# First attention of a four-part model on eight cores: order of the first maxima, their rows, the second pair's loads and the masks

## The edit

The masks are built by GpSimd in the projections' stage, in a part of the same tiles that nothing else uses there, and the casts of the masks go from VectorE to GpSimd. TensorE no longer waits for them at the stage's head; what VectorE still built there, `collapse`, is built ahead of the first W. The step list begins with the 8 X of unit 0 and 2 of unit 1, then R of unit 0, then the other 14 X of unit 1; R of unit 1 follows S of the first key block. In the first steps (s up to 8) the X are brought 2 steps ahead of need in place of 5. SyncE issues the second pair's loads behind the rows of unit 1 in place of ahead of all rows.

```diff
@@ NarrowSteps
         steps, late = [], {}
-        done, turned, before = 0, 0, 0
+        steps += maxima[:until[0] + 2] + [("R", 0)] + maxima[until[0] + 2:until[1]]
+        done, turned, before = until[1], 1, until[1]
         for s in range(len(double) + self.LAG + 2):
-            near = [until[k] for k, at in enumerate(first) if at <= s + self.LEAD]
+            near = [until[k] for k, at in enumerate(first) if at <= s + (self.LEAD if s > 2 * NQ else 2)]
...
-                while turned < len(self.units) and (until[turned] <= settled or turned == k):
+                while s and turned < len(self.units) and (until[turned] <= settled or turned == k):
...
                 for j in (2 * jj, 2 * jj + 1):
+                    if s == 0 and j == 1:
+                        steps.append(("R", 1))
+                        turned = 2
                     steps += new[:1] + [("H", k, j)] + new[1:2] + [("S", k, j)]
@@ attention, SyncE
                 ops.load(sp, 0, NQ - 1)
-                ops.load(sp, 1)
                 for step in plan.steps:
                     if step[0] == "R":
                         max_rows(step[1])
+                        if step[1] == 1:
+                            ops.load(sp, 1)
@@ projections, GpSimd (the same lines leave the attention's GpSimd list; its tensor_copy were VectorE's)
                 ops.clear(pool, s_clear)
+                pool.wait_ge(s_clear, 4)
+                late, ahead = ops.masks(sh)
+                for n in range(3):
+                    pool.memset(ahead[:, n, :], 0.0).then_inc(s_ones, 1)
+                pool.wait_ge(s_ones, 3)
+                for n, shift in enumerate((0, P // 2, -P // 2)):
+                    pool.affine_select(out=ahead[:, n, :], in_=ahead[:, n, :], compare_op=ALU.is_ge, fill=MASKED,
+                                       base=-shift, pattern=[[1, P]], channel_multiplier=-1).then_inc(s_ones, 1)
+                pool.wait_ge(s_ones, 6)
+                half = P // 2
+                pool.tensor_copy(late[:, 0, :], ahead[:, 0, :]).then_inc(s_ones, 1)
+                pool.wait_ge(s_ones, 7)
+                pool.tensor_copy(late[0:half, 1, :], ahead[0:half, 1, :]).then_inc(s_ones, 1)
+                pool.wait_ge(s_ones, 8)
+                pool.tensor_copy(late[half:P, 1, :], ahead[half:P, 2, :])
@@ attention, TensorE
-                pe.wait_ge(s_masks, 1)
                 for step in plan.steps:
...
                     elif kind == "W":
...
+                        if k == 0:
+                            pe.wait_ge(s_masks, 1)
@@ attention, VectorE
-                dve.wait_ge(s_ones, 6)
-                half = P // 2
-                dve.tensor_copy(late[:, 0, :], ahead[:, 0, :])
-                dve.tensor_copy(late[0:half, 1, :], ahead[0:half, 1, :])
-                dve.tensor_copy(late[half:P, 1, :], ahead[half:P, 2, :]).then_inc(s_masks, 1)
-                for h in range(2):
-                    dve.tensor_reduce(collapse[:, h * VC:(h + 1) * VC], ...)
                 for step in plan.steps:
                     kind = step[0]
+                    if step == ("W", 0):
+                        for h in range(2):
+                            m = dve.tensor_reduce(collapse[:, h * VC:(h + 1) * VC], ...)
+                        m.then_inc(s_masks, 1)
```

More of the change, by code:

```diff
@@ L241, in clear, with masks @@
                 pool.memset(t[:].rearrange("p r t -> p (r t)")[late].bitcast(F32), value).then_inc(signal, 1)
+    def masks(self, sh):
+        late = sh.x_own[:].rearrange("p s d -> p (s d)")[:, D + P:D + 2 * P].bitcast(BF16).rearrange(
+            "p (r q) -> p r q", r=2)
+        ahead = sh.Y[:, 3 * NB // 4:7 * NB // 8, :].rearrange("p b d -> p (b d)")[:, 0:3 * P].rearrange(
+            "p (n q) -> p n q", n=3)
+        return late, ahead
     def side(self, t, h, extra=0):
@@ L330, in first_projections @@
         s_load, s_late, s_wh, s_wl, s_clear = (sem(n) for n in ("load", "late", "wh", "wl", "clear"))
-        s_tile, s_high, s_low, s_rows, s_out = (sem(n) for n in ("tile", "high", "low", "rows", "out"))
+        s_tile, s_high, s_low, s_rows, s_out, s_ones = (sem(n) for n in ("tile", "high", "low", "rows", "out", "ones"))
         qkv, rest = slice(0, 3 * D), slice(3 * D, 4 * D)
@@ L533, in narrow_attention @@
         rows = sh.oL[0:2 * BQ].rearrange("p c q -> p (c q)").rearrange("p (r x q) -> p r x q", r=2, x=2)
[L534 to L537, removed]
+        pieces, negmax, inv, collapse = carve(sh.x_own[:].rearrange("p s d -> p (s d)"), (2, 2, BQ, NQ),
+                                              (2, 2 * BQ), (BQ, 2), (2 * VC,))
+        late, _ = ops.masks(sh)
         M = ctx.enter_context(nc.psum_tensor("n_M", [P, RING, TQ], F32))
@@ L596, in values @@
                         "p b (h c) -> p b h c", h=2)).then_inc(s_vp, 1)
[L598 to L604, removed]
                 pool.memset(vp.rearrange("p r b h c -> p (r b h c)"), 0.0).then_inc(s_ones, 1)
-                pool.wait_ge(s_ones, 7)
+                pool.wait_ge(s_ones, 1)
                 for r in range(2):
@@ L609, in _ @@
                 z.then_inc(s_ones, 1)
-                pool.wait_ge(s_ones, 8)
+                pool.wait_ge(s_ones, 2)
                 values(0)
@@ L744, in _ @@
             def _(dve):
-                dve.wait_ge(s_ones, 6)
-                half = P // 2
-                dve.tensor_copy(late[:, 0, :], ahead[:, 0, :])
-                dve.tensor_copy(late[0:half, 1, :], ahead[0:half, 1, :])
-                dve.tensor_copy(late[half:P, 1, :], ahead[half:P, 2, :]).then_inc(s_masks, 1)
-                for h in range(2):
-                    dve.tensor_reduce(collapse[:, h * VC:(h + 1) * VC], sh.ident[:, 2 * h * 32:2 * (h + 1) * 32].rearrange(
-                        "p (g c) -> p c g", g=2)[:, 0:VC, :], AX.X, ALU.add)
                 for step in plan.steps:
                     kind = step[0]
+                    if step == ("W", 0):
+                        for h in range(2):
+                            m = dve.tensor_reduce(collapse[:, h * VC:(h + 1) * VC], sh.ident[
+                                :, 2 * h * 32:2 * (h + 1) * 32].rearrange("p (g c) -> p c g", g=2)[:, 0:VC, :], AX.X, ALU.add)
+                        m.then_inc(s_masks, 1)
                     if kind in ("X", "R", "W"):
```

## The computation

```python
x = x + _layernorm(_L0_attn_ref(_layernorm(x), w_project, w_out))
# _L0_attn_ref, s = 2048, D = 256, 16 heads of 16
qkv = einsum('bsd,od->bso', x, w_project)           # q, k, v: [b, 16, s, 16]
att = einsum('bhqd,bhkd->bhqk', q, k) / sqrt(16)
att = where(triu(ones((s, s)), k=1), -1e9, att)
att = softmax(att, axis=-1)
out = einsum('bhqk,bhkd->bhqd', att, v)
...                                                  # FFN, second attention, experts
```

## Baseline

| | |
|---|---|
| time, median of 3 runs (lowest to highest) | 1242.21 us (1238.38 to 1245.42) |
| the profiled execution's own time | 1236.67 us |
| its span, slowest core | 1234.7 us (cores 1223.8 to 1234.7) |
| PE, DVE, ACT, POOL busy | 88%, 62%, 52%, 21% |
| PEclk in the slices of 62 to 93 and 93 to 123 us | 5 and 6 tenths (of 40 slices, most show 9) |
| VectorE's maxima (L764), 640 of them | 348.0 us, mean 602 ns |
| TensorE's X (L653), 640 of them | 240.3 us, mean 453 ns |

### Its profile

One profiled execution on the slowest core, in us unless ns is written; L12 is line 12 of the kernel. 1 busy time (PEld: TensorE's weight loads), 2 busy tenths in 40 slices (PEclk: granted clock), 3 DMA queues, 4 the chain that ended last, 5 costly groups with the idle time before them and its releaser, 6 DMA issues. The chain is left out here.

```text
span 1234.7 us, 20983 instructions; the slowest of 8 cores (1223.8 to 1234.7 us)
## 1 busy us (share of the span) xinstructions
PE 1087.9 (88%) x7528; PEld 789.4 (64%) x7528; DVE 768.9 (62%) x1739; ACT 646.4 (52%) x1031; POOL 256.7 (21%) x372
## 2 busy tenths in 40 slices
PE   5858999999998999995899997799999999985897
PEld 4633444444443434433788887688888898875797
DVE  4457788878888787843345653655555555543597
ACT  4512667666666666674445543435453545343575
POOL 4010011212212122114203332422312231200100
PEclk9956999999999999997899998799999999996799
DMA  3150041404040404002001000201001101002780
GB/s 107 35 64 1 11 52 23 57 19 52 19 53 19 62 10 53 2 2 73 1 1 36 1 1 1 60 1 35 19 17 36 35 1 35 19 1 69 241 259 9
DMA packets 27265, 49.11 MB, mean 40 GB/s; under 512 B 4891, under 2 KB 20957, under 8 KB 25053
## 3 DMA queue, kind: packets, MB, share of 16 engines
q1 hardware_dynamic: 27165, 47.78, 18.0%
HBM read 34.59 MB, written 0.33 MB: 28 GB/s over the span
## 5 line engine op out<-in xcount | busy, mean ns | idle before, releaser
L764 DVE TENSOR_REDUCE x_own<-n_M 128x1 f32<-128x512 f32 (+3 forms) x640 | 348.0, 602 | 57.6 <-PE n_M L653 51.7
L653 PE MATMUL n_M<-keys,queries 62*128 62x512 f32 (+2 forms) x640 | 240.3, 453 | 42.5 <-DVE x_own L764 27.6
L678 PE MATMUL n_S<-queries,keys 64*128 64x512 f32 (+2 forms) x640 | 229.7, 441 | 14.3 <-DMA queries<-oL 12.1
L653 PEld LDWEIGHTS n_M<-keys,queries 62*128 62x128 f32 x640 | 114.2, 194 | 181.5 <-DVE x_own L764 142.6
L734 ACT ACTIVATE N<-n_S 128x1024 f32<-128x1024 f32 (+3 forms) x160 | 141.2, 897 | 73.1 <-PE n_S L678 71.3
L734 ACT ACTIVATE X<-n_S 128x1024 f32<-128x1024 f32 (+3 forms) x160 | 140.5, 900 | 72.0 <-PE n_S L678 70.1
L678 PEld LDWEIGHTS n_S<-queries,keys 64*128 64x128 f32 x640 | 105.2, 187 | 27.1 <-DMA queries<-oL 12.9
L1513 ACT CAST w_ptH<-w_TR 128x512 fp32r<-128x512 f32 x80 | 46.9, 586 | 106.3 <-PE w_TR L1429 106.3
L1446 PE MATMUL w_O<-w_rowsH,w_ptH 128*128 128x256 f32 x320 | 96.9, 303 | 3.5 <-DVE w_ptL L1627 2.8
L1376 PE MATMUL w_S<-xH,w_reach 128*128 128x512 f32 x256 | 90.0, 403 | 2.1 <-DVE w_reach L1579 1.4
L1446 PE MATMUL w_O<-w_rowsH,w_ptL 128*128 128x256 f32 x320 | 91.1, 285 | 0.0
(11 more groups left out here) (278 smaller groups left out, 2512.9 us busy)
## 6 DMA issues: line engine op xcount, KB each, us to landing
e_wS<-in_expert_weights SPq DMA_DIRECT2D x4, 1920.0 KB, 22.6
X<-in_L_attn_x SPq DMA_DIRECT2D x8, 512.0 KB, 8.4
e_wS<-in_expert_weights SPq DMA_DIRECT2D x2, 1536.0 KB, 12.5
e_gate<-gates SPq DMA_DIRECT2D x4, 704.0 KB, 19.5
queries<-oL SPq DMA_DIRECT2D x128, 2.0 KB
mask_own<-in_L_gate_up SPq DMA_DIRECT2D x8, 256.0 KB, 3.0
keys<-xH SPq DMA_DIRECT2D x16, 128.0 KB, 4.6
queries<-xH SPq DMA_DIRECT2D x16, 128.0 KB, 5.4
```

The costliest lines, as they stand in the source:

```text
L653: m = pe.matmul(out[:, 0:max(width, 2 * P)], ops.side(queries, h)[:, p % 2, i * P:(i + 1) * P], ops.side(keys, h)[:, p % 2, c * TQ:c * TQ ...
L678: m = pe.matmul(S[:, n % 2, h, at:TQ], ops.side(keys, h, 2)[:, p % 2, j * P:(j + 1) * P], ops.side(queries, h, 2)[:, p % 2, qi * TQ + at:( ...
L764: dve.tensor_reduce(pieces[:, k % 2, h, i % BQ, c:c + 1], src[:, 0:width], AX.X, ALU.max)\
```

## Measured

The kernel now needs 1.6% less time.

The changed kernel takes 1221.44 us (median of 4 runs, 1219.07 to 1224.37) against 1242.28 us before; the ratio is 0.9837, 95% interval 0.9809 to 0.9865, so 16.8 to 23.7 us are gone. In some executions of these kernels the cores of one die show a lower granted clock and the time is longer (1288.91 us for one kernel whose other executions took 1232 to 1234); these are left out of the ratios. The profiled execution took 1221.80 us, its span is 1220.0 us (before: 1236.67 and 1234.7), so the two traces differ by less than the medians do: 14.7 us in span.

A forecast was written before the change was run, and what follows sets the result against it. The list was taken as TensorE-bound, shifting as a whole. Three waits go, 3.5 + 8.3 + 3.8 = 15.6 us, and 2.5 us come back, so 13 us off: 1229 us, range 1221 to 1238.

The forecast's parts named there:

- Three waits go, 15.6 us: At the first attention's start, TensorE's waits for masks and for both units' rows go: 3.5, 8.3 and 3.8 us.
- What made the 8.3 us: Before unit 0's first score product: rows, behind SyncE's second-pair loads, would land at 74.3 us, removing the 8.3 us wait.
- The shorter lead gives back 2.5 us: Units 2 and 3, maxima turned one step ahead, each wait 1 to 1.5 us for rows; 2.5 us in all.
- Nothing counted for the clock: TensorE's clock, at half in 95 to 100 us where VectorE sets the pace, was credited with no gain.

## Review

### Why the prediction had the mechanism right and two terms of its sum wrong

The change made the kernel 20.8 us faster (1242.28 to 1221.44 us, ratio 0.9837, interval 0.9809 to 0.9865); the prediction was 13 us, 1229 us in a range of 1221 to 1238. The result lies 0.4 us inside that range, so that it held is close to luck. The main cause: TensorE, which takes its list in order, no longer stands at the head of the first attention for the masks, for the rows of maxima of unit 0 (a unit is a pair of heads and 512 queries) and for unit 1's rows. These three pauses were 3.5, 8.3 and 3.8 us before, and the whole gain in the traces lies there: from the stage's first load to unit 2's output takes 87.1 us before and 70.9 after (mean of 8 cores), and everything behind shifts as a whole. Two terms missed, both on the low side: a charge for turning later units' maxima late, and nothing for the clock.

- *Three waits go, 15.6 us.* Right. The prediction had the rows of unit 0 landed at 74.3 us and the 24 maxima tiles (TensorE's score tiles whose row maxima VectorE takes) at an end at 75; the first score product came at 75.29 us with no gap, and unit 1's came with none. With the masks built in the attention stage again, the stage took 3.8 us more. With the second pair's loads issued ahead of all rows again, TensorE waited 12.4 us at that first product and the kernel took 1233.17 us.
- *What made the 8.3 us.* The rows wait for the later of two things: the turning of unit 0's maxima (the transpose on TensorE that makes rows of them), which stood behind 24 tiles, and SyncE, which was issuing loads until 81.5 us. Moving the loads of the second pair of heads alone saved 3.4 us of the stage, and the new order with early masks but without the move saved 3.9; together they save 16.2. Either part tried alone would have looked nearly worthless. The Trainium skill, "DMA: Bandwidth & Descriptors", section "Anatomy of one DMA — SWDGE (gpsimd) path", says that a DMA's wait for a semaphore is taken by the issuing sequencer before it sends it; the trace agrees: in the changed kernel SyncE sends the second pair's loads only from 80.64 us on, after unit 1's rows, whose maxima were turned at 76.64. As SyncE works through one list, the rows of unit 0 left at 81.52 us behind twelve loads, and leave at 69.62 with those loads behind them.
- *The shorter lead gives back 2.5 us.* This step failed. The maxima tiles of the first steps come 2 steps ahead of need in place of 5, so units 2 and 3 are turned late; the prediction charged each 1 to 1.5 us of waiting for its rows, the rest of their round trip. After the change unit 2 waits at most 0.2 us for its rows on any core, and unit 3 has 0.3 to 0.4. On core 1 from 120 to 140 us (waiter <- releaser: total us, times, longest):

```profile
PE n_S L698 <- DMA queries<-oL: 0.4, 1, 0.4
```

The steps between the turning and the first product hold value products and score products as well as maxima tiles, so they last longer than the 3.6 to 4 us counted for six maxima: on core 1, 4.7 us for unit 2 (101.75 to 106.47) and 5.2 for unit 3 (125.33 to 130.49). With the lead put back to 5 steps the stage took 3.2 us more, so the sign is probably wrong too, but that is one execution against one, and the ratios (0.9854 and 0.9837) have overlapping intervals. In that kernel 15 maxima tiles stand in a row ahead of unit 1's first product, with VectorE busy in every one of 5 us and ScalarE in none, and TensorE is at half clock for 47.8 us of the time from 60 to 150 us, against 34.1.
- *Nothing counted for the clock.* This step failed too. The reason given was one stretch, 95 to 100 us, at half clock with VectorE 96% busy. It says nothing of the stretches behind it, where TensorE has score and value products: eight value products take 1.93 us at half clock and 1.06 at full in the changed kernel, as these two lines of its core 1 show (timeline).

```profile
95.73 1.93 PE L721 MATMUL n_O<-N,Y 128*32 128x512 f32 x8
...
109.08 1.06 PE L721 MATMUL n_O<-X,Y 128*32 128x512 f32 x8
```

Filling the two row waits of the kernel before with 23 useless products, and taking no wait away, brought it to a ratio of 0.9957 (0.9934 to 0.9979) and made the stage 3.9 us shorter. The change itself cut the time at half clock, added up over 60 to 150 us, from 52.9 to 34.1 us, by more than the three pauses' 15.6; what that is worth in the changed kernel no run separates. The Trainium skill, "TensorE: Matmul & The Clock Gate", section "What's actually happening", says that "the default state is throttled, and activity releases the throttle"; the filled kernel agrees, with a granted clock of 0.95 in 85 to 90 us on core 3, where the kernel before had 0.50. In the row of maxima behind it (95 to 100 us) the clock was at 0.50 again, though the profile has TensorE busy for 4.88 of 5 us.
- *A wait that was not foreseen.* The small matrix that sums the output's parts, now built right ahead of its first use, holds TensorE for 1.66 us there. With it built first that wait was gone, but the stage was shorter by 0.7 us only, less than the cores' scatter; its price stays open.

What stays open too: the traces show 14.7 us of span on the slowest core and 16.2 us of stage on average, the medians 20.8 us. A part of the difference is the traced execution of the kernel before, which was faster (1236.67 us) than every one timed (1237.80 or more): its cores' mean span is 1229.3 us, in 20 other executions 1232.1 on average, with a mean granted clock of 0.949 in the one and 0.946 on average in the others. That these lost their time to the clock at the head of the first attention, as single cores did here, would fit, but they have no trace.

### What to carry to other kernels

Where an engine waits for a small DMA, ask what stands ahead of it in the lists of both sides, the engine that makes the data and the queue that sends it: here moving the loads alone was worth 3.4 us, the new order with early masks alone 3.9, and all of it together 16.2. Price a pause of TensorE at more than its length when the work behind it is TensorE's own (filling two pauses of 8.3 and 3.8 us without shortening the wait for their data was worth 3.9), and read the granted clock in the stretches behind the pause, not only in the first of them. When work is brought less far ahead, look at what fills the steps between before charging a wait for it.

### What the runs showed of the hardware

TensorE can stay at half clock while the profile shows it busy. Core 1 of the changed kernel has a granted clock of 0.50 (1.2 GHz) in every stretch of 5 us from 65 to 105 us, with TensorE busy for 4.64 to 4.95 of the 5 us in seven of these eight. Core 4 of the same execution, with the same program, was at full from 85 us on for two stretches. So the return differs from core to core. In the kernel with the sum matrix built first, core 3 was at half clock for 23.9 us between 60 and 150 us and reached unit 2's copy after 66.5 us; core 1 was at half for 54.6 us and reached it after 74.7. Behind that the cores agree: from unit 2's copy to unit 31's each took 414.6 to 414.9 us in the kernels before and after. With 16 products of 128x512 put into a pause of some 8 us, the granted clock rose behind them (0.95 in 85 to 90 us on core 3, 0.50 without them), and in the row of maxima that followed, with TensorE busy for 4.88 of 5 us, it was at half again.
